# First routing in pieces with weights between them, retention's last steps written out, final fetches inside the feed-forward's program

**Profiler page.** One profiled execution on the slowest core, in us unless ns is written; L12 is line 12 of the kernel. 1 busy time (PEld: TensorE's weight loads), 2 busy tenths in 40 slices (PEclk: granted clock), 3 DMA queues, 4 the chain that ended last, 5 costly groups with the idle time before them and its releaser, 6 DMA issues. The chain is left out here.

```text
span 2138.2 us, 26299 instructions
## 1 busy us (share of the span) xinstructions
PE 1682.4 (79%) x9660; PEld 925.5 (43%) x9660; DVE 1664.1 (78%) x3023; ACT 1363.9 (64%) x1659; POOL 1233.3 (58%) x722
## 2 busy tenths in 40 slices
PE   3345899999999982899988998148999999999810
PEld 3122444444444430566666666124444444444300
DVE  4943899999999883778888886637999999999722
ACT  1114899999999880344443443038999999998810
POOL 2674677777887513433344333546677778775146
PEclk9767999999999986999999999569999999999865
DMA  3354323443333313000000000142244333334112
GB/s 161 138 211 143 103 77 132 138 130 103 123 99 95 127 45 99 19 10 7 7 21 16 9 9 11 33 144 89 84 138 138 118 114 108 107 102 127 46 46 77
DMA packets 51586, 187.25 MB, mean 88 GB/s; under 512 B 10593, under 2 KB 12161, under 8 KB 44674
## 3 DMA queue, kind: packets, MB, share of 16 engines
q0 software_dynamic: 42912, 156.31, 22.9%
q1 hardware_dynamic: 8546, 29.26, 3.6%
HBM read 144.60 MB, written 40.93 MB: 87 GB/s over the span
## 5 line engine op out<-in xcount | busy, mean ns | idle before, releaser
L1371 PE MATMUL psum<-basis_h_b,w_b 128*128 128x512 f16 x1140 | 321.6, 385 | 28.1 <-DVE basis_l_b L1133 27.2
L1371 PE MATMUL psum<-basis_h_a,w_a 128*128 128x512 f16 x1140 | 321.3, 384 | 28.2 <-DVE basis_l_a L1133 27.4
L1133 DVE TENSOR_TENSOR basis_l_b<-tbuf_b,basis_h_b 128x1024 f16<-128x1024 f32 (+1 forms) x220 | 254.5, 1165 | 0.0
L1133 DVE TENSOR_TENSOR basis_l_a<-tbuf_a,basis_h_a 128x1024 f16<-128x1024 f32 (+1 forms) x220 | 254.4, 1164 | 0.0
L209 POOL DMA_INDIRECT mw_b<-mw_d,w_row x38 | 217.6, 5726 | 27.0 <-PE psum L1371 19.4
L209 POOL DMA_INDIRECT mw_a<-mw_d,w_row x38 | 217.4, 5722 | 27.2 <-PE psum L1371 19.5
L1252 ACT ACTIVATE tbuf_a<-tbuf_a 128x1024 f32<-128x1024 f32 (+1 forms) x200 | 204.3, 1021 | 6.3
L1252 ACT ACTIVATE tbuf_b<-tbuf_b 128x1024 f32<-128x1024 f32 (+1 forms) x200 | 204.2, 1021 | 6.3
L1128 DVE CAST basis_h_a<-tbuf_a 128x1024 f16<-128x1024 f32 (+1 forms) x220 | 145.5, 661 | 74.6 <-ACT tbuf_a L1252 53.3
L1128 DVE CAST basis_h_b<-tbuf_b 128x1024 f16<-128x1024 f32 (+1 forms) x220 | 145.5, 661 | 57.3 <-ACT tbuf_b L1252 36.0
L1371 PEld LDWEIGHTS psum<-basis_h_b,w_b 128*128 128x128 f16 x1140 | 112.1, 99 | 169.0 <-issue 38.4
(11 more groups left out here) (378 smaller groups left out, 3831.9 us busy)
## 6 DMA issues: line engine op xcount, KB each, us to landing
w_raw<-in_w SPq DMA_DIRECT2D x8, 1024.0 KB, 12.0
w_d<-w_hl SPq DMA_DIRECT2D x8, 512.0 KB, 4.5
w_d<-w_hl SPq DMA_DIRECT2D x4, 1024.0 KB, 5.7
x_all<-in_x SPq DMA_DIRECT2D x1, 2048.0 KB, 8.1
mw_raw<-in_mw SPq DMA_DIRECT2D x2, 1024.0 KB, 15.0
mw_d<-mw_hl SPq DMA_DIRECT2D x2, 1024.0 KB, 5.0
out<-x_all SPq DMA_DIRECT2D x8, 256.0 KB, 2.1
rows_d<-route_rowbuf,slot POOLq DMA_INDIRECT x64
```

What stands on the lines that cost most here:

```text
L1133: nc.vector.tensor_tensor(basis_l[:, q % RB, at], tbuf[:, q % RT, at], basis_h[:, q % RB, at], ALU.subtract).then_inc(dve_low, 1)
L1371: last = nc.tensor.matmul(out, w(b), part(x, b), start=(start and n == 0), stop=(stop and n == 2))
```

**Starting point.**

| | before |
|---|---|
| median of 3 runs | 2139.0 us (2138.16 to 2140.68) |
| the profiled execution, its span | 2139.97 us, 2138.2 us |
| PE, DVE, ACT, POOL busy | 79%, 78%, 64%, 58% |
| first sends of the first routing, first gather of the feed-forward | 65.69 us, 173.17 us |
| scatter of a chunk row, mean, first and second routing | 1242 ns, 1005 ns (x64 each) |
| last send of the second routing, first gather of the second feed-forward | 1395.95 us, 1405.03 us |
| first fetch of the final results, last | 2051.97 us, 2130.78 us |

**Computes.**

```python
def ffn(h):                                # h: 4096 tokens x 128
    probs = softmax(h @ gate_W)            # 8 experts: 4 MLP, 4 KAN
    rw, sel = top_k(probs, 2); rw = rw / rw.sum(-1)
    mlp = gelu(h @ W1 + b1) @ W2 + b2      # FFN 512
    kan = basis(ln(basis(ln(h)) @ S0 + c0)) @ S1 + c1   # 8 grids, basis = 1 - tanh^2
    return sum over the two chosen experts of rw * expert(h)
x = x + 0.5 * ffn(layernorm(x))
x = x + retention(layernorm(x))            # 2 layers, 8 heads, 8 batches x 512 tokens
x = x + 0.5 * ffn(layernorm(x))
```

**Modification.** Three parts. The first routing uses the class `Pieces` (until now for the second alone) with 8 chunks in a piece; `x` is loaded in four parts, and the weights of the experts are prepared after pieces 1, 2 and 3, and behind the lists. Both routings share one set of semaphores, so each wait has an offset. The last two steps of retention's loop and the five behind it become a written sequence on four engines, in which the last batch's closing addition moves from GpSimd to VectorE, and the pieces' PSUM banks change. The final fetches, additions and stores stand at the end of the second feed-forward's program, in its buffer `n_t`; the first's results are still fetched in retention.

```diff
         with ExitStack() as tmp:
-            routing = Routing(0, tmp)
+            routing = Pieces(0, tmp, 8, (0, 1), (2,) * 4, (3,) * 4, of_pieces)
...
-                    sp.dma_start(x_all[:], A["x"]).then_inc(x_in, 16)
+                    for p in range(routing.number):
+                        sp.dma_start(x_all[:, routing.at(p)], A["x"][:, routing.at(p)]).then_inc(x_in[p], 16)
...
-                    dve.wait_ge(x_in, 16)
-                    routing.on_vector(dve)
+                    routing.start(dve)
+                    ask(0)
+                    ask(1)
+                    routing.normalise(dve, 0)
+                    ask(2)
+                    ask(3)
...
+                    for p in range(routing.number):
+                        routing.shift(dve, p)
+                        routing.choose(dve, p)
+                        if p + 1 < routing.number:
+                            routing.normalise(dve, p + 1)
+                        routing.put_in_place(dve, p)
+                        if p == 1:
+                            small_weights()
+                        if p >= 2:
+                            weights(p - 2)
+                    routing.end_lists(dve)
+                    weights(2)
+                    weights(3)
...
                 @block.tensor
+                    for p in range(routing.number):
+                        for g in routing.groups_of(p):
+                            if g >= 2:
+                                pe.wait_ge(routing.a_t_ready, g - 1)
+                            routing.turn(pe, g)
+                        for g in routing.groups_of(p):
+                            if p:
+                                pe.wait_ge(routing.shifted, p)
+                            routing.logits(pe, g)
+                        if p:
+                            pe.wait_ge(routing.is_placed, p)
+                        routing.count_rows(pe, p)
+                        if p >= 2:
+                            sums(p - 2)
+                    sums(2)
+                    sums(3)
...
                 @block.gpsimd
-                    routing.on_gpsimd(pool)
+                    routing.power(pool, 0)
+                    routing.power(pool, 1)
+                    routing.power2(pool, 0)
+                    routing.power(pool, 2)
+                    routing.power(pool, 3)
+                    routing.power2(pool, 1)
+                    for p in range(routing.number):
+                        for j in range(2):
+                            routing.send(pool, p, j)
+                        if p + 2 < routing.number:
+                            routing.power2(pool, p + 2)
+                    routing.end_sends(pool)
...
-        def experts(tag, t0):
+        def experts(tag, t0, combine_in=None):
...
+                        if combine_in is not None:
+                            for g in range(GROUPS):
+                                if g >= 2:
+                                    pool.wait_ge(back_added, combine_in * GROUPS + g - 1)
+                                for j in range(2):
+                                    for c in range(4):
+                                        gather(back[:, g % 2, j, c].bitcast(U32), outs_d[:], slot[:, j, 4 * g + c:4 * g + c + 1]
+                                               ).then_inc(back_in[g % 2], 16)
...
-                    for n in range(-1, put_step(NB - 1) + 5):
+                    for n in range(-1, JOBS):
                         yield of_job(n), of_job(n - 1), of_job(n - 2), of_job(n + 1), n
...
+                        group_inverse(LAST)
+                        routing.normalise(dve, NB - 3)
+                        group_norm(LAST)
+                        routing.put_in_place(dve, NB - 4)
+                        add_attention(LAST)
+                        norm2_ask(LAST)
+                        routing.shift(dve, NB - 3)
+                        norm2_row(LAST)
+                        end_job(LAST - 1)
+                        ask_piece(NB - 2)
+                        routing.choose(dve, NB - 3)
+                        routing.normalise(dve, NB - 2)
+                        routing.put_in_place(dve, NB - 3)
+                        end_job(LAST)
+                        dve.wait_ge(u_ready, LAST + 1)
+                        step(nc.vector.tensor_tensor(x_of(LAST), x_of(LAST), rows_of(LAST)[:], ALU.add))
+                        ask_piece(NB - 1)
+                        routing.shift(dve, NB - 2)
+                        routing.choose(dve, NB - 2)
+                        routing.normalise(dve, NB - 1)
+                        routing.put_in_place(dve, NB - 2)
+                        routing.shift(dve, NB - 1)
+                        routing.choose(dve, NB - 1)
+                        routing.put_in_place(dve, NB - 1)
                         routing.end_lists(dve)
                         routing.select(dve)
...
         experts("a", 0)
         retention()
-        experts("b", TILES)
-        combine(1)
+        experts("b", TILES, 1)
```

More of the change, by code:

```diff
@@ L489, in on_gpsimd, with __init__ @@
                 pool.wait_ge(rows_sent, 16 * (2 * NCH + 1) * (f + 1))
+        of_pieces = {name: sem(f"piece_{name}") for name in (
+            "var_asked", "rstd_given", "var2_asked", "rstd2_given", "a_ready", "a_turned", "a_t_ready", "logits_done", "shifted",
+            "exp_done", "mask_ready", "counted", "is_placed", "rows_ready", "pad_ready", "rows_sent_even", "rows_sent_odd")}
         class Pieces(Routing):
-            def __init__(self, f, tmp, chunks, turn_banks, logit_bank, count_bank):
+            def __init__(self, f, tmp, chunks, turn_banks, logit_banks, count_banks, of_pieces, in_front=(0, 0, 0)):
@@ L508, in __init__ @@
[L508 to L517, removed]
+                self.var_asked = of_pieces["var_asked"]
@@ new lines, in __init__ @@
+                self.rstd_given = of_pieces["rstd_given"]
+                self.var2_asked = of_pieces["var2_asked"]
+                self.rstd2_given = of_pieces["rstd2_given"]
+                self.a_ready = of_pieces["a_ready"]
+                self.a_turned = of_pieces["a_turned"]
+                self.a_t_ready = of_pieces["a_t_ready"]
+                self.logits_done = of_pieces["logits_done"]
+                self.shifted = of_pieces["shifted"]
+                self.exp_done = of_pieces["exp_done"]
@@ L519, in __init__ @@
+                self.mask_ready = of_pieces["mask_ready"]
+                self.counted = of_pieces["counted"]
+                self.is_placed = of_pieces["is_placed"]
+                self.rows_ready = of_pieces["rows_ready"]
+                self.pad_ready = of_pieces["pad_ready"]
+                self.rows_sent = [of_pieces["rows_sent_even"], of_pieces["rows_sent_odd"]]
+                self.p0, self.g0, self.f0 = in_front
                 self.m = chunks
@@ L548, in __init__, with sent @@
                 self.list_buffers(own)
+            def sent(self, k, transfers):
+                return 16 * (self.f0 * (NCH + 1 - k) + transfers)
             def at(self, p):
@@ L554, in turned, with logit, within, each @@
                 return psum[:, self.turn_banks[g % len(self.turn_banks)]]
[L556 to L563, removed]
+            def logit(self, p):
+                return psum[:, self.logit_banks[p], 0:8 * self.m].rearrange("p (c e) -> p c e", e=8)
+            def within(self, p):
+                return psum[:, self.count_banks[p], 128:128 + 8 * self.m]
+            def each(self, p):
+                return psum[:, self.count_banks[p], 256:256 + 8 * self.m]
             def start(self, dve):
@@ L646, in put_in_place @@
                 tt = nc.vector.tensor_tensor
-                each = self.each().rearrange("p (c e) -> p c e", e=8)
-                dve.wait_ge(self.counted, p + 1)
+                each = self.each(p).rearrange("p (c e) -> p c e", e=8)
+                dve.wait_ge(self.counted, self.p0 + p + 1)
                 for c in range(self.m):
@@ L657, in put_in_place @@
                 if p >= 2:
-                    dve.wait_ge(self.rows_sent[p % 2], 16 * 2 * self.m * (p // 2))
+                    dve.wait_ge(self.rows_sent[p % 2], self.sent(p % 2, 2 * self.m * (p // 2)))
                 for j in range(2):
@@ L690, in logits @@
             def logits(self, pe, g):
[L691 to L692 removed]
+                p, k = divmod(g, self.groups)
+                pe.wait_ge(self.a_t_ready, self.g0 + g + 1)
                 for c in range(4):
[L694 removed]
+                    last = nc.tensor.matmul(self.logit(p)[:, 4 * k + c], self.a_t[:, g % 2, c * P:(c + 1) * P],
                                             col("gate", 0, 8), start=True, stop=True)
@@ L698, in count_rows @@
             def count_rows(self, pe, p):
-                pe.wait_ge(self.mask_ready, p + 1)
+                pe.wait_ge(self.mask_ready, self.p0 + p + 1)
                 flat = self.mask[:, self.at(p)].rearrange("p c e -> p (c e)")
```

(153 more changed lines are left out.)

56 lines of the change are left out of this document (24 added, 32 removed).

**Predicted.** Three stretches, each bound by a serial chain on GpSimd or VectorE, were to change: 2139 - 25 (first routing) - 15 (end of retention) - 5 (the end) = 2094 us, range 2080 to 2112.

**After the run.** Faster: a run takes 2.5% less time than it did.

| | before | after |
|---|---|---|
| median | 2139.84 us (2138.16 to 2142.8, 4 runs) | 2085.48 us (2084.0 to 2090.96, 4 runs) |
| the profiled execution, its span | 2139.97 us, 2138.2 us | 2090.96 us, 2089.2 us |
| first send, end of the last send, first gather of the first feed-forward | 65.69, 165.56, 173.17 us | 32.25, 137.31, 144.92 us |
| first gather of the second feed-forward | 1405.03 us | 1361.14 us |
| first fetch of the final results | 2051.97 us | 2001.88 us |

The ratio is 0.9746 (95% interval 0.9732 to 0.9761), which is 54.4 us off 2139.84 us (51 to 57). The profiled execution was the slowest of the four after the change; its span is 49.0 us shorter than before, so about 5 us of the median's gain is not in this trace.

A forecast was written before the change was run, and what follows sets the result against it.

The forecast's parts named there:

- First routing: First program: ranking in pieces of 8 chunks puts the first send at 40 us, sends end near 140 us; gain 25 us.
- The same weight work lies under them: First routing: the sends still take about 100 us, because the same weight work runs under them as before.
- VectorE's weights would end near 135 us: First routing: VectorE's preparation of weights ends near 135 us, with the sends ending near 140 us.
- the danger that GpSimd would starve between the pieces: First routing: gain below 25 us if GpSimd runs out of sends between pieces while VectorE prepares weights.
- End of retention: Retention's end: addition on VectorE, piece 5 chosen before it; its sends may begin near 1345 us; gain 15 us.
- then GpSimd is no longer the queue, VectorE's own order is: End of retention: with piece 7 sent at about 1369 to 1380 us, VectorE's order binds instead of GpSimd's queue.
- The end: Last scatter to first final fetch: 8.85 us, mostly change of program, shrinks to the scatter's landing; gain 5 us.
- the landing term of 3.5 us: Before the final fetches: in one program only the scatter's landing is left, about 3.5 us.
- The strongest way to end slower: First routing: weight work stretches sends to 2.2 us, 65 take 143 us, tail's gain lost; 2157 us, slower chance 0.02.

**Why the prediction was right, and where it was off.**

The kernel went from 2139.84 to 2085.48 us, 54.4 us less; forecast were 2094 us, a gain of 45, in a range of 2080 to 2112. The main cause is the first routing in pieces of 8 chunks: the chain of 65 sends on GpSimd, which had set the end of the first program, starts 33.4 us earlier (32.25 instead of 65.69 us), and the feed-forward 28.25 us earlier. That part alone gave 29.6 us. Holding the first send back by 11.7 us in the changed kernel moved the feed-forward by 12.4 us.

- **First routing: forecast 25 us, measured 28.25 in the trace.** The mechanism was right, both of its sizes were off. The first send was put at 40 us and came at 32.25: the forecast counted a smaller turning and ranking, but not that loading, statistics and the power on GpSimd shrink too (the statistics start at 6.19 us instead of 10.68, the power takes 1.67 us instead of 5.46), so that TensorE's first transposes begin at 12.29 us instead of 26.35. The sends were put at about 100 us and took 105.1 (32.25 to 137.31 us): two powers of 1.68 us now stand between sends, and the 65 sends are busy 82.39 us instead of 80.36. The two errors point opposite ways and cancel in part, which was luck.
- **"The same weight work lies under them", said of the sends: right.** Beside long operations on two inputs (1 us or more, 128 partitions) a send takes about 1.8 to 3.0 us in the changed kernel and 1.75 to 2.31 in the kernel before, beside the reduction 0.97 in both. This is what the Trainium skill's page "SBUF — State Buffer", section "Who interferes with whom", states: an instruction of VectorE with two SBUF inputs holds up a GpSimd instruction that reads SBUF, and a reduction never does. The trace agrees for these indirect sends, whose row numbers lie in SBUF (`slot`).
- **VectorE's weights would end near 135 us: right (134.61 us), but only thanks to the interleaving, to which the forecast gave no size.** It named only the danger that GpSimd would starve between the pieces; GpSimd never did. It was VectorE that would have waited: with all the weights behind the routing it lost 13.4 us to powers queued behind sends and 4.8 us to loads, ended at 150.54 us and set the end itself: the feed-forward began 1.18 us behind it, 6.8 us later than in the changed kernel, and the kernel gained 46.3 us in place of 54.4. Of the first routing's 28.25 us, the pieces alone bring 21.4 and the order of the weights the rest.
- **End of retention: forecast 15 us, measured 17.1 with that part alone (12 to 22).** In the traces the whole stage between the first gathers of the two feed-forwards gained 15.6 us, and 18.6 with that part alone. The landmarks were good: counted from the last job's output, piece 5's sends began 23.0 us later (forecast 26) and piece 7's last ended with the pad at 57.5 us (forecast 61). The step that failed is "then GpSimd is no longer the queue, VectorE's own order is". From 1306.87 to 1352.92 us GpSimd is idle for 0.31 us at most; its queue of 33 sends and three powers binds that whole stretch, and VectorE's last operation of the program ends at 1347.72 us, 5.2 us before it. Of what the forecast named, choosing piece 5 earlier is a small part: from the last job's output to the first gather of the feed-forward are 86.0 us before and 65.8 after, and with piece 5 chosen behind the last addition again they are 70.4, so 4.6 of these 20.2 us. The rest belongs to the addition taken off GpSimd, the written-out order and the PSUM banks together, which no run separates. The order has a share of its own, which the forecast did not name: piece 4's sends begin 11.5 us behind the last job's output instead of 18.0, ahead of the addition in both kernels.
- **The end: forecast 5 us, measured 5.8 alone (4 to 8).** The idle time before the first fetch fell from 8.85 to 2.03 us, more than forecast: the landing term of 3.5 us was too large. But from the last fetch to the end of the span 8.6 us pass instead of 7.4, with the fetches moved alone too, so 1.2 us went back. They lie behind the issue of the last store (3.8 us to the end instead of 2.5); why is not shown. The 64 fetches kept their 1.25 us each, as forecast.
- **The strongest way to end slower, weight work that stretches every send to 2.2 us and a kernel of 2157 us, did not come about.** An issue of 2.2 us holds only for the few beside long two-input work of VectorE; beside the ranking of a piece, in operations of 0.22 us, a send still takes 0.97 us and 0.30 to the next. Sends over 1.6 us were 14 of 65 before and 16 after, so the same weight work under more of the sends slowed hardly more of them.

The sum came out 9 us short because all three terms were a little too small; the parts, measured alone, add to 52.5 us.

**What to carry to other kernels.**

When a long run of cheap issues on one engine sets the end of a stage, look at what its first issue waits for: computing a quarter of the data first is worth most of the head start (28.25 of 33.4 us here), as long as the pieces come faster than they are sent. Then look at the engine that feeds it, since it will run ahead and wait on what is queued behind those issues: put independent work there, or the second chain becomes the end. Where all engines meet between two programs, ask which one comes last before comparing their ends: here GpSimd's last send stood 7.61 us ahead of the next program's first gather, but VectorE's last operation, where it came last, only 1.18 us, so chains that end 2.7 us apart were about 9 us apart in what they could delay. Of the gap at such a meeting, the landing that the data needs stays when the programs are joined: 8.85 us became 2.03.

**What the runs showed of the hardware.**

- An indirect DMA of 128 rows takes GpSimd 0.97 us and 0.30 us to the next, but mostly 1.90 us and up to 3.05 us beside a VectorE operation of 1 us or more on 128 partitions with two inputs in SBUF. One of 3.01 us starts 0.12 us behind the start of a subtraction of 2.29 us and ends 0.84 us after it. Beside two-input operations of 0.22 us it stays at 0.97 us.
- Where all engines meet between two programs, 7.61 us pass from the end of GpSimd's last indirect send to its first gather in the next program (the same in the kernel before and the changed one), and 1.18 us from VectorE's last operation when that came last. How the 7.61 us divide between the landing of the sends, GpSimd's own end and the meeting is not shown.
- Identical code scatters: the four executions of the changed kernel lie between 2084.0 and 2090.96 us, and the kernel before had medians of 2139.84, 2141.79 and 2144.38 us in the three sets of runs. Differences of 2 us between sets are only to be read as ratios, or in the trace of one stage.
